# Channel pairs averaged by a VectorE shuffle instead of a TensorE matmul, and the head of the kernel reordered

### Which function is being tuned?

```python
def _gn(v, G=32, eps=1e-5):              # groups of 2 channels
    g = v.reshape(B_, G, C_ // G, H_, W_)
    m, s = mean and variance of g over (2, 3, 4)
    return ((g - m) / sqrt(s + eps)).reshape(v.shape)

# layer 0: a 3x3 convolution to 192 channels, then a gated recurrence over the 64 steps
y = conv(_gn(x), conv_w) + conv_b
f_gate, i_gate, h_tilde = split(y)       # log_f = log_sigmoid(f_gate - i_gate), ...
x = x + exp(log_h)                       # h_t = f_t h_(t-1) + (1 - f_t) g(h_tilde_t)

# layer 1: batch norm over the pixels whose channel sum is not 0
x = x + masked_batch_norm(_gn(x))
```

### Which lines change?

The channel pairs are averaged on VectorE: a 32-wide shuffle swaps neighbouring partitions, and half of the value is added to half of the neighbour's. The averaging matmul and its constant matrix are gone. A unit of the convolution first waits for the high half of the input and, before its tenth pass, for the low half. In the head, the weights are loaded ahead of the other constants, which come after group 1 and the initial state; the weights are prepared and laid out before the statistics of group 1; the zeroing of the buffers is divided between VectorE and GpSimd, and the zeroing of MK is dropped; ScalarE runs one sigmoid early, and normalizes group 1 after the sigmoid of the initial state.

```diff
         SyncE
             load(At(None, 0))
-            sp.dma_start(staying[:, :], table[:, C_STAY:]).then_inc(s["consts_in"], 16)
             sp.dma_start(once, table[:, 0:C_STAY]).then_inc(s["weights_in"], 16)
...
-            sp.dma_start(small[0:CH, 0:1], b_v[0]).then_inc(s["weights_in"], 16)
+            sp.dma_start(small[0:CH, 0:1], b_v[0]).then_inc(s["bias_in"], 16)
...
             load(At(None, 1))
             for seq in range(SEQS):
...
+            sp.dma_start(staying[:, :], table[:, C_STAY:]).then_inc(s["consts_in"], 16)
             sp.wait_ge(s["own_ready"], 1)

         TensorE
-            pe.wait_ge(s["consts_in"], 16)
...
                 for n, (wpart, xpart, tap) in enumerate(PASSES):
-                    if between and n == AVERAGE_AT:
-                        between(g)
+                    if n == TAPS:
+                        wait(pe, s["xl_ready"], g.value(TILES, TILES))
...
-                mm(stat[:, 0:4 * TILES], const(C_PAIR, 128), mv[:, :, :].rearrange("p k m -> p (k m)"),
-                   start=True, stop=True).then_inc(s["pairs_done"], 1)
...
-                    wait(pe, s["xl_ready"], g.value(TILES, TILES))
+                    wait(pe, s["xh_ready"], g.value(TILES, TILES))
...
             pe.wait_ge(s["weights_laid"], 1)
+            pe.wait_ge(s["consts_in"], 16)

         ScalarE
             act.wait_ge(s["zeroed"], 1)
-            step(At(None, -2))
-            step(At(None, -1))
-
+            nc.scalar.activation(idle[:, 3:4], idle[:, 1:2], ACT.Sigmoid)
+            for k in range(TILES):
+                normal(At(None, 0), k)
+            for k in range(TILES):
+                high(At(None, 0), k)
             act.wait_ge(s["h0_in"], 64)
             for k in range(TILES):
                 nc.scalar.activation(S[:, k, :], H[:, k, :], ACT.Sigmoid).then_inc(s["h_init"], 1)
+            for k in range(TILES):
+                normal(At(None, 1), k)

         GpSimd
-            nc.gpsimd.memset(mv[:, :, :], 0.0)
-            nc.gpsimd.memset(XH[:, :, :], 0.0)
-            nc.gpsimd.memset(XL[:, :, :], 0.0)
-            nc.gpsimd.memset(MK[:, :, :], 0.0).then_inc(s["zeroed"], 1)
+            nc.gpsimd.memset(XL[:, :, :], 0.0).then_inc(s["xl_zeroed"], 1)

         VectorE
-            dve.wait_ge(s["consts_in"], 16)
+            v.memset(mv[:, :, :], 0.0)
+            v.memset(XH[:, :, :], 0.0).then_inc(s["zeroed"], 1)
...
-                wait(dve, s["pairs_done"], g.value(1, 3))
+                wait(dve, s["pairs_ready"], g.value(1, 3))
+                v.tensor_scalar(hv[:, :, :], mv[:, :, :], 0.5, None, ALU.mult)
+                v.stream_shuffle(other[:, :, :], mv[:, :, :], [n ^ 1 for n in range(32)]).then_inc(s["swapped"], 1)
+                wait(dve, s["swapped"], g.value(1, 3))
                 wait(dve, s["r_ready"], g.value(1, 2))
-                pair = stat[:, 0:4 * TILES].rearrange("p (k m) -> p m k", m=2)
-                v.tensor_copy(norm[:, 0, :], pair[:, 0, :])
-                v.tensor_tensor(dm[:, :], mv[:, :, 0], pair[:, 0, :], ALU.subtract).then_inc(s["link"], 1)
+                v.scalar_tensor_tensor(norm[:, 0, :], other[:, :, 0], 0.5, hv[:, :, 0], ALU.mult, ALU.add)
+                v.scalar_tensor_tensor(pv[:, :], other[:, :, 1], 0.5, hv[:, :, 1], ALU.mult, ALU.add)
+                v.scalar_tensor_tensor(dm[:, :], other[:, :, 0], 0.5, hv[:, :, 0], ALU.mult, ALU.subtract)\
+                    .then_inc(s["link"], 1)
...
-                v.scalar_tensor_tensor(ve[:, :], dm[:, :], GN_EPS, pair[:, 1, :], ALU.add, ALU.add)\
+                v.scalar_tensor_tensor(ve[:, :], dm[:, :], GN_EPS, pv[:, :], ALU.add, ALU.add)\
...
             step(At(None, -2))
             taps = CH * TAPS
-            dve.wait_ge(s["weights_in"], 112)
+            dve.wait_ge(s["weights_in"], 64)
...
-            step(At(None, -1))
...
             for p in range(2 * TAPS):
                 last = v.tensor_copy(wst[:, p, :], wprep(p))
             last.then_inc(s["weights_laid"], 1)
+            step(At(None, -1))
...
             dve.wait_ge(s["state_laid"], 1)
+            dve.wait_ge(s["consts_in"], 16)
             for n in range(4):
                 step(At(None, n))
```

More of the change, by code:

```diff
@@ L30 @@
 WSCALE = 4096.0
-AVERAGE_AT = 9
 TAP_ORDER = (4, 0, 1, 2, 3, 5, 6, 7, 8)
@@ L38 @@
 K_S1, K_S2, K_MEAN, K_RSTD, K_FIRST, K_COUNT, K_END = 0, 2, 4, 6, 8, 10, 11
-C_IDENT, C_PAIR, C_FOLD, C_OWN, C_ALL, C_ROW, C_SUM, C_FIRST, C_END = (
-    0, 128, 256, 384, 640, 1152, 1280, 1312, 1376)
-C_STAY = C_PAIR
+C_IDENT, C_FOLD, C_OWN, C_ALL, C_ROW, C_SUM, C_FIRST, C_END = (
+    0, 128, 256, 512, 1024, 1152, 1184, 1248)
+C_STAY = C_FOLD
 def constant_table():
@@ L51, in constant_table @@
     t[:, C_IDENT:C_IDENT + 128] = p[:, None] == p[None]
-    t[:, C_PAIR:C_PAIR + 128] = 0.5 * (p[:, None] // 2 == p[None] // 2)
     t[:, C_FOLD:C_FOLD + 128] = p[:, None] % CH == p[None] % CH
@@ L157, in preact_kernel @@
         mv = sb("mv", [128, 2 * TILES, 2])
+        hv = sb("hv", [128, 2 * TILES, 2])
+        other = sb("other", [128, 2 * TILES, 2])
+        pv = sb("pv", [128, 2 * TILES])
         dm = sb("dm", [128, 2 * TILES])
@@ L163, in preact_kernel @@
         scales = sb("scales", [128, 2, 2 * TILES])
-        idle = sb("idle", [128, 3])
+        idle = sb("idle", [128, 4])
         keep = sb("keep", [128, 4, K_END])
@@ L180, in preact_kernel @@
         stat = ctx.enter_context(nc.psum_tensor("stat", [128, HALF], f32))
-        names = """consts_in h0_in weights_in prep zeroed transposed split_ready h_init
+        names = """consts_in h0_in weights_in bias_in prep zeroed xl_zeroed transposed split_ready h_init
             xn_ready xh_ready xl_ready conv_done f_done hid_done g_ready fh_ready h_ready x1_ready
-            bn1_done bn2_done pairs_ready pairs_done link ve_ready power_done
+            bn1_done bn2_done pairs_ready swapped link ve_ready power_done
             columns r_ready y_ready sums_done mask_ready ym_ready sq_done stored
@@ L375, in _ @@
             sp.dma_start(X[CH:128, WT, 0:taps], w_v[2 * CH:3 * CH, :]).then_inc(s["weights_in"], 16)
-            sp.dma_start(small[0:CH, 0:1], b_v[0]).then_inc(s["weights_in"], 16)
-            sp.dma_start(small[0:CH, 1:2], b_v[1]).then_inc(s["weights_in"], 16)
-            sp.dma_start(small[CH:128, 0:1], b_v[2]).then_inc(s["weights_in"], 16)
+            sp.dma_start(small[0:CH, 0:1], b_v[0]).then_inc(s["bias_in"], 16)
+            sp.dma_start(small[0:CH, 1:2], b_v[1]).then_inc(s["bias_in"], 16)
+            sp.dma_start(small[CH:128, 0:1], b_v[2]).then_inc(s["bias_in"], 16)
             load(At(None, 1))
@@ L439, in _, with unit @@
             mm = nc.tensor.matmul
-            pe.wait_ge(s["consts_in"], 16)
-            def unit(g, part, h, between=None):
+            def unit(g, part, h):
                 if not g.exists():
-                    if between:
-                        between(g)
                     return
@@ L498, in step @@
                     wait(pe, s["f_done"], g.value(2, 1))
-                unit(g, 0, 1, between=average)
+                unit(g, 0, 1)
                 if g.exists():
@@ L668, in _ @@
                 nc.gpsimd.memset(scales[:, n, TILES:2 * TILES], sign)
-            nc.gpsimd.memset(mv[:, :, :], 0.0)
-            nc.gpsimd.memset(XH[:, :, :], 0.0)
-            nc.gpsimd.memset(XL[:, :, :], 0.0)
-            nc.gpsimd.memset(MK[:, :, :], 0.0).then_inc(s["zeroed"], 1)
-            pool.wait_ge(s["zeroed"], 1)
+            nc.gpsimd.memset(XL[:, :, :], 0.0).then_inc(s["xl_zeroed"], 1)
+            pool.wait_ge(s["xl_zeroed"], 1)
             def low(g, k):
@@ L849, in _ @@
             taps = CH * TAPS
-            dve.wait_ge(s["weights_in"], 112)
-            then(v.tensor_copy(ident16[:, :], once[:, C_IDENT:C_IDENT + 128]))
+            dve.wait_ge(s["weights_in"], 64)
+            v.tensor_copy(ident16[:, :], once[:, C_IDENT:C_IDENT + 128])
             w = X[:, WT, 0:taps]
             then(v.tensor_tensor(X[0:CH, WT, 0:taps], X[0:CH, WT, 0:taps], X[0:CH, WT + 1, 0:taps], ALU.subtract))
-            then(v.tensor_tensor(small[0:CH, 0:1], small[0:CH, 0:1], small[0:CH, 1:2], ALU.subtract))
-            step(At(None, -1))
-            v.tensor_copy(own[:, 1:2], small[:, 0:1])
-            then(v.tensor_scalar(own[:, 2:3], small[:, 0:1], 0.5, None, ALU.add))
             then(v.tensor_reduce(small[:, 2:3], w, AX, ALU.max, apply_absolute_value=True))
@@ L862, in _ @@
                                  ALU.bitwise_and))
-            v.tensor_scalar(own[:, 0:1], small[:, 3:4], 1.0 / (WSCALE * XSCALE), None, ALU.mult)\
-                .then_inc(s["own_ready"], 1)
+            v.tensor_scalar(own[:, 0:1], small[:, 3:4], 1.0 / (WSCALE * XSCALE), None, ALU.mult)
             then(v.reciprocal(small[:, 7:8], small[:, 3:4]))
@@ L869, in _ @@
             v.tensor_tensor(split[:, 1024:1024 + taps], w, split[:, 0:taps], ALU.subtract).then_inc(s["split_ready"], 1)
+            dve.wait_ge(s["bias_in"], 48)
```

(3 more changed lines are left out.)

### What does the profiler show before the change?

How to read it: one execution, slowest core, us unless ns; L and a number is a source line. 1 busy time by engine, 2 the same in 40 slices (tenths; PEclk the granted TensorE clock), 3 DMA queues, 4 the chain that set the end, 5 groups by cost and what they waited for, 6 DMA issues and landing times.

```text
span 1973.0 us, 65778 instructions
## 1 busy us (share of the span) xinstructions
PE 1745.3 (88%) x28602; PEld 848.8 (43%) x28602; DVE 1542.0 (78%) x2489; ACT 1210.0 (61%) x1220; POOL 866.3 (44%) x538
## 2 busy tenths in 40 slices
PE   3999999999999999999999999999999994434444
PEld 2555555555555555555555555555555552000000
DVE  3688888888888888888888888888888876666667
ACT  2466666666666666666666666666666654666678
POOL 4455555555555555555555555555555542000000
PEclk9999999999999999999999999999999996555555
DMA  7244444444444444444444444445333223999999
GB/s 173 75 123 124 127 128 130 130 130 130 127 126 127 127 127 127 127 126 127 129 130 130 130 130 130 130 130 138 91 88 87 57 66 130 387 423 423 423 369 314
DMA packets 100245, 318.04 MB, mean 161 GB/s; under 512 B 11104, under 2 KB 45024, under 8 KB 86688
## 3 DMA queue, kind: packets, MB, share of 16 engines
q1 hardware_dynamic: 100000, 314.19, 52.9%
HBM read 191.99 MB, written 122.16 MB: 159 GB/s over the span
## 4 chain that ended last, share of the span: by engine, by line
PE 82%; DMA 10%; ACT 5%; DVE 2%; SPq 1%; issue 1%; POOL 0%; ACTq 0%; POOLq 0%; DVEq 0%
PE conv L459 77%; DMA out_dram<-Y 5%; PE sums L483 3%; DMA out_dram<-S 2%; ACT Y L646 2%; DMA out_dram<-F 2%; PE stat L472 1%; SPq L427 1%; ACT S L646 1%; ACT F L646 1%; ACT Y L654 1%; DMA XA<-in_x 1%; ACT S L654 0%; DVE Y L939 0%; DMA MB<-mask_dram 0%
## 5 line engine op out<-in xcount | busy, mean ns | idle before, releaser
L459 PE MATMUL conv<-XH,wst 64*64 64x496 f16 (+3 forms) x18432 | 1058.7, 378 | 2.5 <-DVE wst L872 2.5
L459 PEld LDWEIGHTS conv<-XH,wst 64*64 64x64 f16 x18432 | 532.0, 107 | 508.4 <-issue 53.6
L689 POOL TENSOR_TENSOR X<-X,H 128x1024 f32<-128x1024 f32 x128 | 360.7, 2818 | 610.0 <-DVE H L800 610.0
L459 PE MATMUL conv<-XL,wst 64*64 64x496 f16 (+3 forms) x9216 | 546.6, 379 | 0.0
L459 PEld LDWEIGHTS conv<-XL,wst 64*64 64x64 f16 x9216 | 264.0, 107 | 222.3 <-issue 2.4
L572 ACT ACTIVATE F<-conv,both 128x1024 f32<-128x1024 f32 x128 | 154.3, 1205 | 314.2 <-PE conv L459 314.2
L582 ACT ACTIVATE S<-conv,both 128x1024 f32<-128x1024 f32 x128 | 154.3, 1205 | 311.5 <-PE conv L459 306.8
L816 DVE SCALAR_TENSOR_TENSOR Y<-MB,Y 128x1024 f32<-128x1024 f16 x128 | 285.6, 2266 | 2.4 <-DMA MB<-mask_dram 2.4
L538 PE MATMUL conv<-MA,wst 32*128 32x512 f16 x256 | 131.1, 616 | 158.2 <-ACT Y L646 74.4
L680 POOL TENSOR_TENSOR XL<-XN,XH 128x1024 f16<-128x1024 f32 x128 | 261.1, 2063 | 14.9 <-ACT XH L564 14.9
L696 POOL TENSOR_TENSOR pw<-ve,power 128x4 f32<-128x4 f32 x67 | 131.1, 1957 | 155.7 <-DVE ve L784 155.7
(11 more groups left out here) (116 smaller groups left out, 1234.4 us busy)
## 6 DMA issues: line engine op xcount, KB each, us to landing
X<-in_x SPq DMA_DIRECT2D x128, 512.0 KB, 6.6
x_dram<-X SPq DMA_DIRECT2D x52, 1024.0 KB, 5.8
X<-x_dram SPq DMA_DIRECT2D x34, 1024.0 KB, 11.8
XA<-in_x SPq DMA_DIRECT2D x128, 256.0 KB, 7.4
MB<-mask_dram SPq DMA_DIRECT2D x128, 256.0 KB, 4.0
out_dram<-Y SPq DMA_DIRECT2D x64, 512.0 KB, 8.1
out_dram<-F SPq DMA_DIRECT2D x32, 512.0 KB, 8.1
out_dram<-S SPq DMA_DIRECT2D x32, 512.0 KB, 8.5
```

Of the source, the lines that this page charges most:

```text
L459: last = mm(square(to)[:, top:bottom, left:right], wst[rows_of(from_half), TAPS * wpart + tap, outs], source.rearrange("p (a b) -> p a b", ...
L689: nc.gpsimd.tensor_tensor(at, at, pixels(H, h), ALU.add).then_inc(s["x1_ready"], 1)
```

### What were the times without the change?

| what | value |
|---|---|
| median of 3 runs | 1976.18 us (1974.09 to 1977.09) |
| the profiled execution's own time | 1974.79 us |
| its span | 1973.0 us |
| TensorE matmul busy | 1745.3 us (88%) |
| VectorE busy | 1542.0 us (78%) |
| ScalarE busy | 1210.0 us (61%) |
| GpSimd busy | 866.3 us (44%) |
| mean granted TensorE clock, share of full speed | 0.916 |
| chain that ended last: convolution matmuls (L459) | 77% |
| the same chain: averaging matmul (L472) | 1% |

### What did the forecast say?

The prediction took TensorE to bound the loop: 1976.2 us less 27 us for the averaging matmul and 9 us in the head gives 1940 us, with 1932 to 1951 us as the range.

### Did it help?

Faster: a run takes 1.8% less time than it did.

The kernel after the change takes 1940.19 us (median of 4 runs, 1937.64 to 1941.99) against 1975.82 us for the kernel before beside it (median of 4 runs): 35.6 us less, a ratio of 0.9821 with a 95% interval of 0.9805 to 0.9836.

A forecast was written before the change was run, and what follows sets the result against it.

The forecast's parts named there:

- TensorE sets the loop: Loop: TensorE sets the time; the two-pass fp32 averaging matmul costs it about 0.43 us in each of 64 groups, 27 us.
- The added waits on the low half: Convolution units: waiting for the low half of the input should cost nothing, since that half is made long before.
- VectorE's new work: Loop: copy, shuffle and small operation add perhaps 0.4 us per group, off the path; VectorE loses 2.5 us waits for TensorE.
- The head gives 9 us: Head: unbroken weight preparation starts convolution about 9.8 us earlier, statistics perhaps a microsecond earlier; late constants count against; 9 us net.
- The later stages only move forward: After the convolution: later stages only move forward; the sum gives them no gain or loss of their own.
- The strongest way to the other side: Loop: several-us shuffle makes TensorE wait, 0.6 us per group lost beyond 0.43 gained, no head gain; about 1987 us; slower 0.03.

### Why was the prediction right?

It gave 1940 us as the sum of 27 us in the loop and 9 us in the head, and 1940.19 us was measured. The main cause is the averaging matmul's removal from TensorE's stream, 27.3 us of the 35.6 us. That the sum came within 0.2 us is in part luck: in the head two terms were each too small, and their errors went against each other. Point by point:

- **TensorE sets the loop, and the averaging matmul costs it 0.43 us per group, 27 us in all.** Right, and the main cause of the result. The unit that held the matmul went from 6.30 to 5.86 us. With the matmul alone replaced by the shuffle, the kernel took 1947.94 us, 27.3 us less than the kernel before; with an idle fp32 matmul put back into the changed kernel it took 1967.31 us, 27.1 us more. The prediction took the price from the unit's length, where the chain of waits shows only 0.32 us per matmul, its two passes together; 64 times 0.32 would have been 20 us. The length was the better measure, because the stream also pauses for 0.10 us ahead of the intruder. That pause goes with the array's form: an idle fp16 matmul of 128x128 shows the same 0.10 us and cost 13.4 us in all, one of 64x64 shows none and cost 0.9 us. The Trainium skill, page "TensorEngine Tiling (Array Packing)", section "Key Properties", says that a change of tiling mode drains TensorE; these two runs agree, at about 0.2 us per excursion to the other form and back.
- **The added waits on the low half cost nothing.** Right: the unit that gained the wait and lost the matmul takes 5.86 us, and 5.87 us in the kernel that lost the matmul and gained no wait.
- **VectorE's new work, some 0.4 us per group, is off the path.** The second half is right, the size is not: it left out that VectorE can be held up by GpSimd (below). VectorE's busy time rose by 85.7 us, 1.3 us in each of 67 calls; the scaled copy alone is 70.8 us of it, 1.06 us on average where it takes 0.17 us with GpSimd idle. TensorE lost nothing by it: VectorE had waited 2.5 us per group for the averages, and the loop's chain is TensorE's alone.
- **The head gives 9 us: 9.8 us by preparing the weights in one run, about 1 us by earlier statistics, and so some 1.8 us less by the late constants.** The mechanism is right, and the net as near as these runs can tell: the kernels with and without the new head differ by 7.8 us (1947.94 against 1940.19), by their ratios to the kernel before by some 9.7 us. In the profiled executions the convolution begins 8.2 us earlier than in the kernel before. The two terms inside were off: the weights are laid 11.6 us earlier (35.31 to 23.73 us) in place of 10.8, of which 1.08 us is the earlier first statistics; then TensorE stands 3.4 us, until 27.14 us, for the constants, in place of 1.8. With the wait moved to the first matmul that reads them, the convolution began at 23.31 us, and the kernel took 1938.24 us, which is not clear of the changed kernel's time.
- **The later stages only move forward.** Nearly. In the profiled execution the stretch from the end of the convolution to the output stage was 1.6 us longer and the output stage 2.0 us longer. The first goes with GpSimd's wait behind VectorE (below). The output stage, which no edit touches, took 299.8 to 301.3 us in the profiled executions of the kernel before and of all five experiments, and 302.8 us in that of the changed kernel, the longest of its four executions (1941.99 us); why that one was longer stays open.
- **The strongest way to the other side, a shuffle of several us and about 1987 us.** It did not come: the shuffle takes 0.15 us. The 1987 us go with 0.6 us lost against 0.43 us gained per group; 0.6 us beyond the gain, as the sentence has it, would be about 2015 us.

The loop's 27.3 us and the head's 7.8 us make 35.1 us of the 35.6 us measured.

### What carries over to other kernels?

Where one engine runs without a gap, price an intruder by how much longer the stretch around it is than its undisturbed neighbour, not by the intruder's own busy time; a tiny matmul here cost 0.43 us, of which the chain names 0.32 us and most of the rest is a pause ahead of it that no row carries in its name. If such a matmul has to stay in a stream of tiled matmuls, the stream's tile form and, where its precision allows, a 16-bit type make it nearly free (one idle 64x64 fp16 matmul per group cost 0.9 us in all, the 128x128 fp32 one 27; work that needs 128x128 would take more than one of them, which no run tried). The same pause still stands in each group of the changed kernel, ahead of the channel sums, which use the array as 128x32: 36 passes take 2.06 us before them (1009.49 to 1011.55) and 1.96 us elsewhere (1001.67 to 1003.63). In a head, look for waits that stand ahead of the first instruction that needs the data: 3.4 us of TensorE waiting stood on constants first read by the third group's step. Moving that wait let the convolution begin 3.8 us earlier; what that gives in the whole kernel is not settled (1938.24 against 1940.19 us).

### What did the runs show of the hardware?

**A small VectorE operation can wait for a large one of GpSimd.** The timelines of both engines after the change (DVE is VectorE, POOL is GpSimd, whose row holds two subtractions, one after the other), in the loop:

```profile
999.66 1.13 DVE L769 TENSOR_SCALAR hv<-mv 128x8 f32<-128x8 f32 x1
...
996.70 4.07 POOL L671 TENSOR_TENSOR XL<-XN,XH 128x1024 f16<-128x1024 f32 x2
```

and a group later:

```profile
1021.46 4.09 POOL L671 TENSOR_TENSOR XL<-XN,XH 128x1024 f16<-128x1024 f32 x2
1024.42 1.15 DVE L769 TENSOR_SCALAR hv<-mv 128x8 f32<-128x8 f32 x1
```

The scaled copy of 8 elements ends within 0.02 us of GpSimd's subtraction both times (1000.79 and 1000.77 us; 1025.57 and 1025.55 us); in the head, with GpSimd idle, it took 0.17 us. The Trainium skill, page "SBUF — State Buffer", section "Who interferes with whom", says that a `tensor_scalar` can take the port pair that VectorE and GpSimd share, and that the second of the two then blocks until the first has finished; the trace agrees, with 1.13 us against 0.17 us.

**The other way round it lengthened the tail.** After the last convolution, GpSimd's two multiplications of 4 elements, 0.20 us each in the kernel before, stand behind VectorE's masked product, a multiplication by the mask:

```profile
1615.31 1.23 DVE L812 SCALAR_TENSOR_TENSOR Y<-MB,Y 128x1024 f32<-128x1024 f16 x1 [0.69 <-DMA MB<-mask_dram]
1615.79 0.81 POOL L691 TENSOR_TENSOR norm<-pw,scales 128x4 f32<-128x4 f32 x1
1616.46 0.08 DVE L812 DVE_READ_ACCUMULATOR Y<-MB,Y 128x1 f32 x1
1616.46 1.22 DVE L812 SCALAR_TENSOR_TENSOR Y<-MB,Y 128x1024 f32<-128x1024 f16 x1
1616.55 1.19 POOL L693 TENSOR_TENSOR norm<-pw,scales 128x4 f32<-128x4 f32 x1
```

Each ends as VectorE's operation ends (1616.60 and 1616.54 us; 1617.74 and 1617.68 us), and 1.6 us is added to a chain on which GpSimd stands. In the kernel before, the mask came later and the two did not meet: GpSimd's last multiplication ended at 1653.02 us and VectorE's product began at 1653.08 us. It is a matter of timing: the stretch from the convolution to the output stage, 33.5 us before and 35.1 us after, took 33.4 to 34.8 us in the five experiments, which all have the shuffle.
